# The tail of a Perceiver layer: the gate and down weights asked for at another point, attention by token halves, and another ranking of the experts

## What was changed

- Opening: the first key projection waits for the high parts of the context alone, and for the low parts at its third term. The maxima go through DRAM from ScalarE's DMA queue and no longer from the sync engine's, behind the first stack of keys.
- Weights: the last three quarters of gate and down are asked for once z is ready.
- Convolution and scan: the products on ones around them (20 and 24) are dropped. ScalarE scales y straight from PSUM, the taps are added onto the scan's state, TensorE adds the convolution's centre tap, ScalarE takes the sum from PSUM, `gate_lo(0)` moves behind the convolution, and the sum of squares is added on VectorE and takes one product.
- Gate and up: the six terms run in another order, so that the gate's low part is needed fourth.
- Experts: the work runs in the order q, k, v for the first 128 tokens and then for the other 128. Attention of the first half (with no keys beyond its own) runs between the projections of the second, the causal mask is added by a product, the ranking of experts takes 128x32 operations in place of 128x512, and the low part of the output weights moves from VectorE to GpSimd.

```diff
-PROJ_BANK = [0, 6, 2, 0, 6, 0]
+PROJ_BANK = [0, 6, 2, 0, 6, 2]
+ORDER = [(0, 0), (1, 0), (2, 0), (0, 1), (1, 1), (2, 1)]
+MIX_BANK, OUT_BANK = (0, 6), (4, 2)
+MASKED_AT = -1.0e30
...
                 stack_keys(r, (0, 0), 0)
 
-                sp.wait_ge(max_negated, r.before + 1)
-                sp.dma_start(max_dram, neg_max[:, :].bitcast(F32)).then_inc(max_stored, 16)
-                sp.wait_ge(max_stored, 16 * (r.before + 1))
-                sp.dma_start(q_stk[3 * DH:STACK, :, :].bitcast(F32),
-                             max_dram.rearrange("(o h t) q -> o h (t q)", o=1, t=QT)).then_inc(max_placed, 16)
                 stack_keys(r, (0, 0), 1)
...
             for rest, (a, z) in enumerate(((0, 1), (1, CHUNKS))):
+                if rest == 1:
+                    sp.wait_ge(z_ready, QT)
                 sp.dma_start(wgate[:, :, a * 512:z * 512], wgate_d.rearrange("(c p) n -> p c n", p=P)[:, :, a * 512:z * 512]
...
-            pool.wait_ge(escores_scaled, 1)
-            pool.affine_select(out=sc, in_=sc, compare_op=ALU.is_ge, fill=LOWEST, base=0,
-                               pattern=[[P, QT], [-1, T]], channel_multiplier=1).then_inc(masked, 1)
...
+            pool.wait_ge(proj_used, 1)
+            pool.wait_ge(hi_done["oproj"], 1)
+            for half in range(2):
+                part = slice(half * ET // 2, (half + 1) * ET // 2)
+                pool.tensor_tensor(oproj_lo[:, part, :], oproj[:, part, :], oproj_hi[:, part, :].bitcast(F32),
+                                   ALU.subtract).then_inc(lo_done["oproj"], 1)
...
+                    if lows is not None and i == 2 * CT:
+                        pe.wait_ge(ctx_lo_done, lows)
...
-                pe.wait_ge(ctx_lo_done, CT * (r.past + 1))
+                pe.wait_ge(ctx_hi_done, CT * (r.past + 1))
...
-            idle_products(20, 5)
...
-                pe.wait_ge(scanned, c + 1)
+                pe.wait_ge(y_scaled, CT + c + 1)
+                pe.matmul(ps[:, c, 0:T], ident[:, :], conv[:, c, :], start=False, stop=False, skip_group_check=True)
+            for c in range(CT):
+                pe.wait_ge(right_added, c + 1)
                 pe.matmul(ps[:, c, 0:T], ident[:, :], state[:, c, :], start=False, stop=True, skip_group_check=True
                           ).then_inc(z_turned, 1)
 
-            idle_products(24, 5)
-
             def sum_squares():
 
-                for c in range(CT):
-                    pe.wait_ge(squared, c + 1)
-                    mm = pe.matmul(ps[:, 0, 0:T], ones[:, :], squares[:, c, :], start=(c == 0), stop=(c == CT - 1))
-                mm.then_inc(sums_made, 1)
+                pe.wait_ge(squares_added, 2)
+                pe.matmul(ps[:, 0, 0:T], ones[:, :], squares[:, 0, :], start=True, stop=True).then_inc(sums_made, 1)
...
-                for w_hi, w_lo, half in ((gate_hi[:, ch % 2], chunk(wgate_r, ch), 0),
-                                         (chunk(up_hi[ch // 2], ch % 2), chunk(wup_r, ch), 1)):
-                    for i, (w, z_part) in enumerate(((w_hi, zz_hi), (w_lo, zz_hi), (w_hi, zz_lo))):
-                        if f == 0 and i == 2:
-                            pe.wait_ge(zz_lo_done, CT)
-                        for c in range(CT):
-                            mm = pe.matmul(ps[:, 4 + f % 2, half * T:(half + 1) * T], w[:, c, at:at + P], z_part[:, c, :],
-                                           start=(i == 0 and c == 0), stop=(i == 2 and c == CT - 1),
-                                           skip_group_check=True)
+                g_hi, g_lo = gate_hi[:, ch % 2], chunk(wgate_r, ch)
+                u_hi, u_lo = chunk(up_hi[ch // 2], ch % 2), chunk(wup_r, ch)
+                for i, (half, w, z_part) in enumerate(((0, g_hi, zz_hi), (1, u_hi, zz_hi), (1, u_lo, zz_hi),
+                                                       (0, g_lo, zz_hi), (0, g_hi, zz_lo), (1, u_hi, zz_lo))):
+                    if i == 3 and f % CF == 0:
+                        pe.wait_ge(lo_done["wgate"], ch + 1)
+                    if i == 4 and f == 0:
+                        pe.wait_ge(zz_lo_done, CT)
+                    for c in range(CT):
+                        mm = pe.matmul(ps[:, 4 + f % 2, half * T:(half + 1) * T], w[:, c, at:at + P], z_part[:, c, :],
+                                       start=(i == 0 and c == 0), stop=(i >= 4 and c == CT - 1), skip_group_check=True)
...
-            idle_products(24, 5)
-            pe.wait_ge(z3_ready, QT)
+            idle_products(12, 5)
             for t in range(QT):
+                pe.wait_ge(z3_ready, t + 1)
                 for c in range(CT):
-                    mm = pe.transpose(ps[:, 2 + c // 2, (c % 2) * T + t * P:(c % 2) * T + (t + 1) * P],
-                                      z3[:, t, c * P:(c + 1) * P], ident[:, :])
-            mm.then_inc(z3_turned, 1)
-            idle_products(8, 5)
+                    mm = pe.transpose(ps[:, 2 + t, c * P:(c + 1) * P], z3[:, t, c * P:(c + 1) * P], ident[:, :])
+                mm.then_inc(z3_turned, 1)
+                if t == 0:
+                    idle_products(4, 5)
...
+            def expert_scores(t):
+
+                pe.wait_ge(qkT_copied, t + 1)
+                pe.wait_ge(causal_set, 2)
+                keys = (t + 1) * P
+                pe.matmul(ps[:, 4 + t, 0:keys], qkT[:, 0, t * P:(t + 1) * P], qkT[:, 1, 0:keys], start=True, stop=False,
+                          skip_group_check=True)
+                pe.matmul(ps[:, 4 + t, t * P:keys], ident[:, :], causal[:, :], start=False, stop=True,
+                          skip_group_check=True).then_inc(escores_made, 1)
+
+            def turn_exps(t):
+
+                pe.wait_ge(pr_ready, t + 1)
+                for k in range(t + 1):
+                    mm = pe.transpose(ps[:, 4 + t, (2 + k - (1 - t)) * P:(3 + k - (1 - t)) * P], pr[:, t, k * P:(k + 1) * P],
                                       ident[:, :])
-            mm.then_inc(pr_turned, 1)
-            idle_products(10, 5)
-            pe.wait_ge(prT_copied, 1)
-            pe.wait_ge(qkv_ready, 3 * QT)
-            for t in range(QT):
-                for k in range(QT):
-                    mm = pe.matmul(ps[:, 4, 64 + t * EH:64 + (t + 1) * EH], prT[:, k, t * P:(t + 1) * P], qkv[:, 2, k, :],
-                                   start=(k == 0), stop=(k == QT - 1), skip_group_check=True)
-            mm.then_inc(attended, 1)
-            idle_products(12, 5)
-            for t in range(QT):
-                pe.wait_ge(mixed_ready, t + 1)
-                for e in range(ET):
-                    mm = pe.transpose(ps[:, (0, 6)[t] + e // 4, (e % 4) * P:(e % 4 + 1) * P],
+                mm.then_inc(pr_turned, 1)
+
+            def attend_experts(t):
+
+                pe.wait_ge(prT_copied, t + 1)
+                pe.wait_ge(qkv_ready, 3 * t + 3)
+                at = 2 * P * (1 - t)
+                for k in range(t + 1):
+                    mm = pe.matmul(ps[:, 4 + t, at:at + EH], prT[:, k, t * P:(t + 1) * P], qkv[:, 2, k, :], start=(k == 0),
+                                   stop=(k == t), skip_group_check=True)
+                mm.then_inc(attended, 1)
...
+            for i, (w, t) in enumerate(ORDER):
+                name = ("wq_e", "wk_e", "wv_e")[w]
+                pe.wait_ge(z3_hi_done, t + 1)
+                pe.wait_ge(hi_done[name], 2)
+                if i == 2:
+                    pe.wait_ge(z3T_copied, QT)
+                if i >= 3:
+                    pe.wait_ge(proj_used, i - 2)
+                if i == 1:
+                    turn_logits()
+                if i == 4:
+                    turn_queries(0)
+                for half in range(2):
+                    if i == 4 and half == 1:
+                        expert_scores(0)
+                    if i == 5:
+                        if half == 0:
+                            turn_exps(0)
+                        else:
+                            attend_experts(0)
+                    cols = slice(half * 512, (half + 1) * 512)
+                    w_hi, w_lo = wproj_hi[w][:, :, cols], wproj_lo[w][:, :, cols]
+                    for n, (z_part, w_part) in enumerate(((z3_hi, w_hi), (z3_hi, w_lo), (z3_lo, w_hi))):
+                        if n == 1:
+                            pe.wait_ge(lo_done[name], half + 1)
+                        if n == 2:
+                            pe.wait_ge(z3_lo_done, t + 1)
+                            if i == 5 and half == 1:
+                                turn_queries(1)
+                                turn_mixed(0, 0)
+                                turn_mixed(0, 1)
+                        for c in range(CT):
+                            mm = pe.matmul(ps[:, PROJ_BANK[i] + half, :], z_part[:, c, t * P:(t + 1) * P],
+                                           w_part[:, c, :], start=(n == 0 and c == 0),
+                                           stop=(n == 2 and c == CT - 1))
+                    if i == 5:
+                        mm.then_inc(last_half_made, 1)
```

(176 more changed lines are left out.)

173 lines of the change are left out of this document (43 added, 130 removed).

## The computation

```python
x = x + cross_attention(layernorm(x), ctx)      # 16 heads of 32, 25088 keys, softmax over the keys

y  = rmsnorm(layernorm(x), norm_w)              # x1 = layernorm(x) is also the residual in this part
u  = x1 + conv3(y, conv_w) + conv_b + scan(h = tanh(a) * h + b * y)
zz = rmsnorm(u, mlp_norm_w)
x  = x + u + (silu(zz @ w_gate + b_gate) * (zz @ w_up + b_up)) @ w_down + b_down   # 512 -> 2048 -> 512

h  = layernorm(x)                               # experts: 16, head width 64
logits = normalize(h) @ normalize(sim) - sigmoid(gates)
rw = softmax over the experts with logit > 0, or over the top 2 where none is
q, k, v = sum_e rw[e] * (h @ proj[e])           # each (256, 16, 64) summed over e
attn = causal_softmax(q @ k.T / 8) @ v
x  = x + sum_e (attn * rw[e]) @ o_proj[e]
```

## Baseline

| | |
|---|---|
| time, median of 3 | 2033.81 us (2033.80 to 2035.13) |
| the profiled execution: time, span | 2034.29 us, 2032.5 us |
| TensorE clock granted, mean | 0.998 |
| TensorE busy, weight loads busy | 2011.1 us (99%), 1607.8 us (79%) |
| VectorE, ScalarE, GpSimd busy | 1473.5, 1072.6, 18.8 us |
| chain that ended last | PE 96%, DVE 2%, ACT 1%, issue 1%, DMA 1% |

### One profiled run, no edit

How to read it: one execution, slowest core, us unless ns; L and a number is a source line. 1 busy time by engine, 2 the same in 40 slices (tenths; PEclk the granted TensorE clock), 3 DMA queues, 4 the chain that set the end, 5 groups by cost and what they waited for, 6 DMA issues and landing times.

```text
span 2032.5 us, 41080 instructions
## 1 busy us (share of the span) xinstructions
PE 2011.1 (99%) x15315; PEld 1607.8 (79%) x15315; DVE 1473.5 (72%) x1570; ACT 1072.6 (53%) x1279; POOL 18.8 (1%) x23
## 2 busy tenths in 40 slices
PE   9999999999999999999999999999999999998999
PEld 7787787778777877787787778777877787785997
DVE  6777777777777777777777777777777777775776
ACT  4555555555555555555555555555555555554551
POOL 1000000000000000000000000000000000001000
PEclk9999999999999999999999999999999999999999
DMA  7445445444444454454444544544544445437230
GB/s 213 117 115 132 98 101 134 111 109 110 114 121 99 111 134 100 100 130 114 110 107 114 124 99 107 134 104 103 124 114 115 102 114 129 98 84 252 82 135 11
DMA packets 112809, 234.83 MB, mean 116 GB/s; under 512 B 20129, under 2 KB 21889, under 8 KB 106497
## 3 DMA queue, kind: packets, MB, share of 16 engines
q1 hardware_dynamic: 112770, 234.32, 46.4%
HBM read 77.95 MB, written 0.54 MB: 39 GB/s over the span
## 4 chain that ended last, share of the span: by engine, by line
PE 96%; DVE 2%; ACT 1%; issue 1%; DMA 1%; SPq 0%; POOLq 0%; ACTq 0%; DVEq 0%
PE ps L627 26%; PE ps L624 26%; PE ps L656 19%; PE ps L668 17%; PE ps L882 2%; PE ps L860 1%; PE ps L583 1%; PE ps L986 1%; DMA arena<-in_wk 1%; DVE wdown L1546 0%; PE ps L776 0%; DVE wdown L1541 0%; DVE wup_r L1367 0%; PE ps L642 0%; ACT arena L1028 0%
## 5 line engine op out<-in xcount | busy, mean ns | idle before, releaser
L1272 DVE TENSOR_TENSOR arena<-arena 128x1024 f32<-128x1024 f32 x392 | 480.5, 1226 | 387.4 <-ACT arena L1028 366.7
L1028 ACT ACTIVATE arena<-ps 128x1024 f32<-128x1024 f32 x392 | 380.8, 1024 | 476.6 <-PE ps L656 395.8
L1272 DVE TENSOR_TENSOR arena<-arena,probs_high 128x1024 f32<-128x1024 f32 x390 | 477.8, 1225 | 58.0 <-ACT probs_high L1028 33.4
L656 PEld LDWEIGHTS ps<-q_stack,k_stack 97*128 97x128 f32 x3136 | 421.5, 191 | 69.3 <-issue 40.9
L656 PE MATMUL ps<-q_stack,k_stack 97*128 97x256 f32 x3136 | 450.7, 286 | 4.0 <-ACT arena L1028 2.0
L1028 ACT ACTIVATE probs_high<-ps 128x1024 f32<-128x1024 f32 x392 | 380.2, 1025 | 118.5 <-DVE arena L1272 78.9
L627 PE MATMUL ps<-ctx_high,w_split 128*128 128x512 f32 x1568 | 392.8, 393 | 1.9 <-DVE staging_r L1237 1.9
L624 PE MATMUL ps<-w_split,ctx_high 128*128 128x512 f32 x1568 | 392.9, 393 | 0.0
L627 PEld LDWEIGHTS ps<-ctx_high,w_split 128*128 128x128 f32 x1568 | 282.3, 189 | 52.7 <-issue 2.3
L624 PEld LDWEIGHTS ps<-w_split,ctx_high 128*128 128x128 f32 x1568 | 281.9, 189 | 50.5
L1035 ACT ACTIVATE k_split<-ps,small 128x512 fp32r<-128x512 f32 x196 | 135.1, 690 | 239.7 <-PE ps L627 239.6
(11 more groups left out here) (227 smaller groups left out, 775.7 us busy)
## 6 DMA issues: line engine op xcount, KB each, us to landing
k_stack<-k_split SPq DMA_DIRECT2D x1176, 128.0 KB, 2.5
staging<-in_ctx SPq DMA_DIRECT2D x49, 1024.0 KB, 5.5
wup<-in_wup SPq DMA_DIRECT2D x2, 2048.0 KB, 11.9
wup<-in_wproj SPq DMA_DIRECT2D x2, 2048.0 KB, 10.8
wgate<-in_wgate SPq DMA_DIRECT2D x1, 3072.0 KB, 15.9
wdown<-in_wdown SPq DMA_DIRECT2D x1, 3072.0 KB, 23.9
wgate<-in_wproj SPq DMA_DIRECT2D x1, 2048.0 KB, 8.8
oproj<-in_oproj SPq DMA_DIRECT2D x1, 2048.0 KB, 14.6
```

Source lines behind the costliest of these rows:

```text
L656: mm = pe.matmul(ps[:, 2 * (s % 2) + j // 2, (j % 2) * T:(j % 2 + 1) * T], stk[0:STACK, HG * g + j, kt * P:(kt + 1) * P], q_stk[0:STACK, H ...
L1028: act.activation(probs(s), ps[:, 2 * (s % 2):2 * (s % 2) + 2, :], ACT.Exp, scale=SCALE).then_inc(exp_done, 1)
L1272: v.tensor_tensor(acc[:, HG * g:HG * (g + 1), :], acc[:, HG * g:HG * (g + 1), :], probs(s), ALU.add).then_inc(summed, 1)
```

## A guess before measuring

TensorE was taken to bound the key loop, left alone, and chains of short steps across engines the opening and tail. Terms sum to -24.5 us, 4 us are given back: 2013.5 us, range 2007 to 2020.

## Timing with the edit

Change in run time: -1.1%.

The changed kernel takes 2012.11 us (median of 4 runs, 2011.23 to 2015.28), against 2034.19 us before: ratio 0.9894, 95% interval [0.9876, 0.9911]. The profiled execution took 2011.27 us with a span of 2009.5 us, 23.0 us shorter than the span before.

What follows compares the result with a forecast made beforehand.

Steps and rivals of the forecast that it cites:

- Opening, -2 us forecast: Opening: low parts, 2.4 us, no longer stand ahead of the first key projection, covered by its first two terms; about -2 us.
- Y's transposes, -6.5 us forecast: Tail: without products on ones and with six of eight megabytes requested later, y's transposes start near 1873.5 us; -6.5 us.
- the same term as the products: Tail, y's transposes: dropping products on ones and asking for weights later were priced together at -6.5 us.
- Convolution's chain, -3 us forecast: Tail: 5.5 us on ones covered a VectorE and ScalarE chain; direct scaling and shorter sum remove part; -3 us.
- z3 by halves, -3 us: Behind the gate steps: z3 was turned after 5.4 us on ones; by halves the first projection starts about 3 us sooner.
- the experts, -10 us: Experts: one half's attention under the other's projections brings the stretch nearly to TensorE's 45 us and small products; about -10 us.
- TensorE's own 45 us: Experts: TensorE's own time, with six projections needing 33 us and the output product 11.1 us; the stage nearly falls to it.
- attention under projections: Experts: one half's attention runs under the other's projections, where routing, sums and serial attention stood between them; about -10 us.
- 4 us given back for fetches and a low clock: Allowance of 4 us for instruction fetches meeting the delayed transfers and products at a lower clock where fillers are gone.
- The delayed weights: Gate and down weights, strongest way to the other side: they land some 20 us late, time about 2038 us; slower 0.03.

## Looking back

### Why the prediction was right, and where its steps missed

The forecast was 2013.5 us, 2007 to 2020, faster; the kernel takes 2012.11 us, 22.1 us less than before. Two things make the difference. Behind the branch, the stretch from the first residual addition to the first down product fell from 36.95 to 25.68 us, 11.3 us: TensorE no longer issues 20 products on ones across an instruction gap of 3.8 us and a clock of 0.63 before it turns y, and the convolution's chain is shorter. Behind the down products the experts' part fell from 65.8 to 55.9 us, 9.9 us, of which 5.8 us hang on VectorE being rid of two subtractions. Put alone into the kernel before, the first part of this (late request and no products on ones) gave 8.4 us and the experts' part, together with the new opening, 9.8 us.

- **Opening, -2 us forecast: missed.** The first key product starts sooner, 1.3 us on average over four traces each, but the first scores start at 46.8 us on average over four traces without the change and at 46.9 us over four with it. The step that failed was that a sooner first product shortens what follows. TensorE then waited 0.95 us for the split of the keys on ScalarE, behind the value weights' landing and split and the query bias.
- **Y's transposes, -6.5 us forecast: right in kind, too small.** They came 13.3 us behind the residual addition, and now come 4.7 us behind it, 8.6 us less. The forecast left some 2 us between y and its transposes; they start 0.6 us after VectorE begins to write y. That TensorE's 3.8 us gap is instructions that come late because of the weight transfers is shown. With only the request made later, the same instructions met a gap of 1.3 us, and the kernel took 2029.28 us against 2035.16 us. And in all five traces with a gap, it ends 2.3 to 2.6 us behind one transfer of 0.02 MB in a DMA queue of the kind "instruction"; that transfer stands 6.5 to 6.9 us behind the residual addition with the request at the branch, and 3.4 to 3.9 us behind it with the late one. The Trainium skill ("Runtime: NRT & Kernel Launch", "Instruction fetch mechanics") says that a sequencer fetches its next 16 KiB of instructions through a DMA queue of its own, that this is mostly hidden, and that a taken branch can stall for it. The traces agree on the queue and the size, 23 transfers and 0.38 MB in the kernel before. Mostly hidden is borne out by the later transfers of that queue, behind which the chain has no gap above 0.2 us; at this one place it wasn't, and the gap was 1.2 to 4.1 us in five traces. No run here sets the branch itself apart.
- **The late request itself** stood in the same term as the products. In the kernel as changed it is worth far less than alone: undone there, the stretch grew by 1.35 us and the ratio, 0.9893, could not be told from 0.9894. Nor could the ratio with both edits in the kernel before, 0.9958, from that with only the products left out, 0.9957. With the products gone TensorE waits for y and reaches the place of the gap 7.7 us behind the residual addition in place of 5.1 us, so that of the same late arrival, 9 us behind it, only 1.7 us are left as a gap.
- **Convolution's chain, -3 us forecast: 2.7 us between the two traces.** From y's transposes to the first down product it takes 21.0 us for 23.7 us. Against a kernel that has the late request and lacks the 20 products on ones, all that was changed in the convolution and the order of terms takes the whole stretch from 29.9 to 25.7 us; part of those 4.2 us is a half clock in that trace.
- **z3 by halves, -3 us, and the experts, -10 us: together 9.9 us for 13.** The first projection starts 4.2 us behind the down products in place of 7.8 us (1954.60 less 1950.40; 1971.37 less 1963.59), as forecast, but routing (the ranking of experts and their weights) starts 15.6 us behind them for 15.9 us, as VectorE has four low parts of 2.3 us to make first (1956.12 to 1966.08 us). So this step took TensorE's start for the start of the chain. Counted from the first projection, the part falls from 58.0 to 51.7 us, 6.3 us and not 10, and does not come near TensorE's own 45 us. Counted from routing it falls by 9.6 us: ranking from 7.0 to 5.6 us, and from the first weighting to the output product 22.0 us for 31.7 us; the output product takes 12.7 us for 11.2 us, as the second half's attention now lies inside it.
- **The experts' cause was not only attention under projections, as put.** With the two subtractions of the output weights put back on VectorE, the experts' part grew by 5.8 us and the kernel took 2019.47 us; the halves, the masking and the ranking keep 4.1 of the 9.9 us in that kernel. From 1960 to 1985 us of the changed kernel's trace VectorE is busy for 23.8 of 25 us, so it bounds this part as well as TensorE.
- **4 us given back for fetches and a low clock: not seen.** In the changed kernel's trace no gap follows, the mean granted clock is 1.00 and the stretch is 25.7 us; in another trace with the same code there, at 0.67 from 1874 to 1878 us, it is 25.8 us. TensorE waits for VectorE and ScalarE in this stretch, so a half clock hides. The delayed weights cost nothing either: from the first to the last down product it takes 60.1 us for 60.0 us.

That the time came within 1.4 us of the forecast is in part luck: in the pair of traces the terms gained 3.3 us less than their 24.5 us, and the 4 us given back did not have to be.

The 2.0 us by which the main loop ends sooner in the one pair of traces is not the change's: over four traces each the residual addition starts at 1866.4 and 1866.6 us. Of the 2.0 us, 1.3 us came with a granted clock of 0.63 for 1.00 from 1838 to 1842 us.

### What to carry to other kernels

Products that only keep TensorE's clock up are instructions too: behind a branch, with transfers filling the DMA, they can stand in the chain, and with them a gap that hangs on when the transfers were asked for. Such a gap can be told from a wait for data: look for transfers in the queues of the kind "instruction" just ahead of its end. Before a change is priced by an engine that starts sooner, find what the next step waits for: twice here (the opening's first key product, z3's first projection) an engine began 1 to 4 us sooner and the next result came when it did before. Work on the bounding engine that nobody waits for soon (a weight's low part) should go to an idle engine, or behind the steps on which others hang.

### What the runs showed of the hardware

- TensorE's fourteenth row behind the branch issued 8.8 to 9.4 us behind the residual addition in four traces with 6 MB of weights asked for at the branch (DMA share 1.02 to 1.05 from 1870 to 1874 us), and 6.4 us behind it in the one trace with the late request (share 0.38) in which TensorE came early enough to wait. Each time that was 2.3 to 2.6 us behind a transfer of 0.02 MB in the queue q8 of the kind "instruction".
- The granted clock fell after waits of TensorE, and not in every run: 1.2 GHz (0.50) from 1872 to 1878 us without products on ones and with early transfers, 1.00 in the changed kernel's trace, 0.67 from 1874 to 1878 us in a trace with the same code there. Eight transposes took 1.97 us at half clock and 1.04 us at full clock.
- A subtraction of 128x2048 took 2.28 us on VectorE, and two of them 9.21 us on GpSimd, beside VectorE's weighted sums, whose 128x1024 products kept their 1.22 us.
